# Sending routed rows to their experts two tiles at a time, in half as many steps of the attention

### Which function is being tuned?

```python
x = _layernorm(x + _L0_attn_ref(x, Wq, Wk, Wv, Wp, bp))
x = _layernorm(x + _L0_xattn_ref(ctx_1024, x, conv_w, conv_b, 512, 512, 4))
x = _layernorm(x + _L0_ffn_ref(x, Wg, W1, W2))
# attention, per batch and head
attn = softmax((q * scale) @ k.T); out = attn @ v
# ffn: each expert takes at most N // E = 128 tokens of each batch
expert_inputs = einsum("bnd,bnec->becd", token_inputs, dispatch)
h = gelu(einsum("becd,edh->bech", expert_inputs, W1))
expert_outputs = einsum("bech,ehd->becd", h, W2)
output = einsum("becd,bnec->bnd", expert_outputs, combine)
```

### What does the change do?

`plan` has sends at the early and late places of steps 28 and 29 only, and `send` sends two tiles instead of one, with its three waits once for both. The tail calls it four times instead of eight.

```diff
@@ def plan(self, b, s): early
-                 29: [("send", b, 2)],
-                 30: [("send", b, 4)],
-                 31: [("send", b, 6)]}.get(s, [])
+                 29: [("send", b, 2)]}.get(s, [])
@@ late
                 28: [("send", b, 1)],
-                29: [("send", b, 3)],
-                30: [("send", b, 5)],
-                31: [("send", b, 7)]}.get(s, [])
+                29: [("send", b, 3)]}.get(s, [])
@@
-    def send(self, pool, b, t, sent):
+    def send(self, pool, b, i, sent):
         pool.wait_ge(self.rows_ready, b + 1)
         pool.wait_ge(self.ids_set, b + 1)
         pool.wait_ge(self.consts_set, self.CONSTS)
-        T = self.TB * b + t
-        pool.indirect_dma_start(
-            out=self.xe_dram[:, :], out_offset=bass.IndirectOffsetOnAxis(ap=self.send_to[:, T:T + 1], axis=0),
-            in_=self.x2[:, t, :], in_offset=None).then_inc(sent, 16)
+        for t in range(2 * i, 2 * i + 2):
+            T = self.TB * b + t
+            pool.indirect_dma_start(
+                out=self.xe_dram[:, :], out_offset=bass.IndirectOffsetOnAxis(ap=self.send_to[:, T:T + 1], axis=0),
+                in_=self.x2[:, t, :], in_offset=None).then_inc(sent, 16)
@@ build_tail, gpsimd
-            for t in range(TB):
-                route.send(pool, b, t, late_sent)
+            for i in range(TB // 2):
+                route.send(pool, b, i, late_sent)
```

### What did one profiled run look like?

How to read it: one execution, slowest core, us unless ns; L and a number is a source line. 1 busy time by engine, 2 the same in 40 slices (tenths; PEclk the granted TensorE clock), 3 DMA queues, 4 the chain that set the end, 5 groups by cost and what they waited for, 6 DMA issues and landing times. The chain is left out here.

```text
span 1949.6 us, 30788 instructions
## 1 busy us (share of the span) xinstructions
PE 1855.6 (95%) x11400; PEld 1182.7 (61%) x11400; DVE 1219.9 (63%) x2145; ACT 863.7 (44%) x1118; POOL 1353.7 (69%) x727
## 2 busy tenths in 40 slices
PE   7899999999999999999999999999999989788996
PEld 5555555556665565556665555566655644687886
DVE  5565666666666667666666577666666677534553
ACT  3343444444345543444454443444445433546663
POOL 1688778788578767896678676976687776534453
PEclk9999999999999999999999999999999999888999
DMA  4300000012311000122111000121110102622330
GB/s 146 90 23 17 23 17 23 17 38 78 97 43 40 17 23 17 36 74 87 44 52 31 17 23 23 60 71 50 43 40 18 33 12 82 189 91 87 123 109 33
DMA packets 134223, 104.25 MB, mean 53 GB/s; under 512 B 58172, under 2 KB 120764, under 8 KB 133052
## 3 DMA queue, kind: packets, MB, share of 16 engines
q1 hardware_dynamic: 131004, 93.81, 16.2%
q0 software_dynamic: 3072, 8.46, 1.2%
HBM read 69.15 MB, written 29.43 MB: 51 GB/s over the span
## 5 line engine op out<-in xcount | busy, mean ns | idle before, releaser
L958 POOL TENSOR_TENSOR prob_sum<-prob_sum,probs 128x1024 f32<-128x1024 f32 (+1 forms) x384 | 905.9, 2359 | 201.3 <-ACT probs L1174 169.4
L1230 DVE TENSOR_REDUCE max_of<-spare_ps 128x1 f32<-128x512 f32 x1024 | 656.8, 683 | 345.1 <-PE spare_ps L1053 335.0
L1174 ACT ACTIVATE probs<-score_ps 128x1024 f32<-128x1024 f32 x512 | 502.1, 1025 | 684.9 <-PE score_ps L1074 682.2
L1088 PE MATMUL av_ps<-probs,v 128*64 128x512 f32 x2048 | 487.9, 602 | 3.0 <-ACT probs L1174 1.6
L1088 PEld LDWEIGHTS av_ps<-probs,v 128*64 128x64 f32 x2048 | 129.8, 136 | 241.4 <-issue 221.0
L954 POOL TENSOR_TENSOR prob_sum<-probs 128x1024 f32<-128x1024 f32 (+1 forms) x64 | 150.3, 2349 | 146.8 <-ACT probs L1174 146.8
L1053 PE MATMUL spare_ps<-k_hi,q_hi 64*128 64x512 f32 x1024 | 230.2, 444 | 21.6 <-DVE max_of L1230 20.8
L1053 PEld LDWEIGHTS spare_ps<-k_hi,q_hi 64*128 64x128 f32 x1024 | 98.6, 185 | 225.8 <-issue 189.1
L1074 PE MATMUL score_ps<-q_hi,k_hi 64*128 64x512 f32 x1024 | 210.1, 406 | 1.1 <-DVE o_in L1280 0.9
L1074 PE MATMUL score_ps<-q_hi,k_lo 64*128 64x512 f32 x1024 | 204.1, 394 | 0.0
L1074 PE MATMUL score_ps<-q_lo,k_hi 64*128 64x512 f32 x1024 | 202.9, 392 | 0.0
(11 more groups left out here) (224 smaller groups left out, 2373.9 us busy)
## 6 DMA issues: line engine op xcount, KB each, us to landing
o_transposed<-o_out SPq DMA_DIRECT2D x64, 256.0 KB, 2.1
w_raw<-in_L_ffn_W_dram SPq DMA_DIRECT2D x16, 1024.0 KB, 5.7
o_in<-o_transposed SPq DMA_DIRECT2D x28, 512.0 KB, 4.0
w_raw<-in_L_attn_Wq_dram SPq DMA_DIRECT2D x64, 64.0 KB, 2.3
w_raw<-in_L_attn_Wk_dram SPq DMA_DIRECT2D x64, 64.0 KB, 2.2
wv_raw<-in_L_attn_Wv_dram SPq DMA_DIRECT2D x32, 128.0 KB, 3.0
shift_rows<-neg_rows SPq DMA_DIRECT2D x256, 1.0 KB
x<-in_x_dram SPq DMA_DIRECT2D x4, 1024.0 KB, 5.9
```

The costliest lines, as they stand in the source:

```text
L958: pool.tensor_tensor(out, out, probs[:, n % RING, heads], ALU.add).then_inc(prob_added, 1)
L1088: last = pe.matmul(av_ps[hd * E:(hd + 1) * E, :], v[:, quad % 2, kt, 2 * first_head + hd, :], probs[:, n % RING, hd, :], start=(kt == 0), ...
L1174: act.activation(probs[:, n % RING], score_ps[n % 2][:, :, :], ACT.Exp).then_inc(probs_ready, 1)
L1230: dve.tensor_reduce(max_of[:, u % 2, kh, j, hd:hd + 1], bank[:, :], AX.X, ALU.max).then_inc(pass_read, 1)
```

### How fast was the old version?

| | before |
|---|---|
| time, median of 3 | 1951.35 us (1950.56 to 1953.73) |
| profiled execution: its time, its span | 1951.35 us, 1949.6 us |
| busy: PE, PEld, DVE, ACT, POOL | 95%, 61%, 63%, 44%, 69% |
| additions of the exponentials on POOL (L958) | 905.9 us busy in 384 instructions |
| sends to `expert_rows` (L392) | 32, median 0.988 us each |
| mean granted clock of TensorE | 0.98 |

### What was expected?

The prediction took TensorE to bound the kernel around the change; longer waits of 3.5 + 3.5 + 1.2 us in batches 0, 1 and 2 made +8.2 us, to 1959.5 us, between 1955 and 1963, with slower at 0.85.

### Faster or slower?

Run time went up by 0.66%.

| | before | after |
|---|---|---|
| time, median | 1950.95 us (4 runs, 1949.38 to 1953.73) | 1964.8 us (4 runs, 1963.28 to 1965.84) |
| ratio | | 1.0066, 95% interval 1.0054 to 1.0079 |
| span of the profiled execution | 1949.6 us | 1963.0 us |
| mean granted clock of TensorE | 0.98 | 0.974 |
| busy PE, POOL | 1855.6, 1353.7 us | 1864.4, 1352.3 us |

The changed kernel is 13.9 us slower, where 8.2 us were forecast with a range up to 1963 us. GpSimd's work stayed the same, and TensorE, which has no new work, is busy for 8.8 us more: 4.7 us of that lie around the sends of batches 0 and 1, and 5.1 us in the tail, where the mean granted clock was 0.89 instead of 0.92 and the length grew by 1.1 us only; between the two groups of sends it is 1.5 us less.

A forecast was written before the change was run, and what follows sets the result against it.

The forecast's parts named there:

- TensorE is the bound and waits for GpSimd's last addition: Around batch 0's sends, 792 to 840 us: TensorE, 95% busy over the span, pauses once, 1.63 us, for GpSimd's seventh addition.
- Three more sends delay it by 3.4 to 3.8 us: First send unit of batches 0 and 1: six sends ahead instead of three lengthen TensorE's wait, +3.5 us per batch.
- Batch 2 adds 1.2 us: Batch 2's sum near 1632 us: three sends more, less slack and GpSimd's waiting for ScalarE, leave TensorE about 1.2 us.
- The sum of +8.2 us: Whole kernel: longer waits in batches 0, 1 and 2 add 3.5 + 3.5 + 1.2 us, the tail nothing.
- The prediction's way to the other side: After the sends: later short waits (20.8 us on VectorE's maxima) shrink, ending about 1951 us; within 0.2% had chance 0.12.

### Why was the prediction right in direction and too small?

The main cause of the measured 13.9 us is a wait of TensorE that grew and then cost a second time through the clock. The attention goes in units of one pair of heads and half the queries of a batch. GpSimd adds up a unit's eight tiles of exponentials in seven additions, and a matmul of TensorE that sums the result over the partitions waits for the seventh. The change put six sends of routed rows ahead of that addition in GpSimd's order instead of three. In the changed kernel TensorE waited 5.30 and 5.17 us there in batches 0 and 1 instead of 1.63 and 1.44 us, and behind both waits it ran at half its clock (granted 0.50 instead of 1.00). From the sum ahead of a batch's sends to the sum of the second unit behind it, these stretches of the two batches took 53.95 and 53.30 us instead of 47.65 and 47.50 us: 12.1 us of the 13.4 us by which the profiled spans differ. Of these 12.1 us, 7.4 are the longer waits and 4.7 the clock.

- **TensorE is the bound and waits for GpSimd's last addition: right.** With the same pairs placed so that only two sends stand ahead of it, the kernel took 1.0003 of the time before (0.9992 to 1.0013), with waits of 1.65 and 1.46 us. So neither the pairing nor the back-to-back issue costs anything that can be measured; the order against the last addition does.
- **Three more sends delay it by 3.4 to 3.8 us in each of batches 0 and 1, and nothing is given back: right.** The first sum came 3.73 and 3.69 us later, 1.24 us for each send. The second unit, with two sends fewer ahead of its last addition, gave TensorE nothing back, since TensorE had not been waiting there.
- **Batch 2 adds 1.2 us: right in kind, but the number does not follow from its terms.** The prediction has three sends more (3.4 to 3.8 us), 1.9 us that TensorE had to spare and 1.4 us that GpSimd had been waiting for ScalarE; that leaves 0.1 to 0.5 us, not 1.2. Measured was a wait of 0.48 us, and the stretch grew by 0.7 us. With batch 2 and the tail alone changed the ratio was 1.0008 (0.9999 to 1.0018), and that stretch was again 0.7 us longer.
- **The sum of +8.2 us: this is the step that failed.** Its terms, all of them waits, measured 3.73 + 3.69 + 0.68 = 8.1 us. The term for the clock was missing. A wait was priced at its own length only, as if TensorE went on at full speed behind it. The granted clock fell from 1.00 to 0.50 before the wait had ended and the sum took 1.98 us instead of 1.08. That cost 2.57 and 2.11 us, 4.7 us together. Four throwaway matmuls put ahead of the wait left the sum as late as without them (27.52 us behind the one ahead in both), shortened the idle stretch to 1.84 and 1.67 us, kept the clock at 1.00 and brought this back: the next sum followed after 23.82 and 23.81 us instead of 26.41 and 25.93, and the median fell from 1965.91 to 1961.96 us on the same chip.
- **The prediction's way to the other side, that TensorE's later short waits shrink and absorb the new one: it did not happen.** TensorE's waits for VectorE's maxima were 20.8 us in total before and after.
- **A part of the difference has nothing to do with the sends.** Behind one of these waits, of 2.2 us, between batch 0's sends and batch 1's, the clock fell to 0.50 in the profile of the kernel before and stayed at 1.00 in that of the changed one, and the stretch there took 363.7 us instead of 365.2. It took 363.6 us too with the sends of both batches as before, and 365.1 us with them as after the change and the throwaway matmuls added. Without this 1.5 us the changed kernel's profile would have lain further still from the forecast: in that much the number came out nearer by luck.

The missing term could be estimated from the trace of the kernel before. TensorE's longest wait for the same addition there is one of 4.0 us, early in the attention; its timeline row, and the stretches around it, show the sum slowed and the clock down:

```profile
79.72 1.59 PE L1099 MATMUL spare_ps<-prob_sum,ones 128*64 128x512 f32 x4 [4.00 <-POOL prob_sum L958]
```

```profile
80.00:82.00 2.00, 2.00 (x8) 0.66 (x6) 0.64 (x1) 0.00 (x0) 1.98 (x1) 0.54 0.00 0
82.00:84.00 2.00, 2.00 (x14) 1.56 (x12) 1.36 (x3) 0.24 (x1) 0.00 (x0) 0.61 0.00 0
```

The waits of 1.63 and 1.44 us left the sum at 1.08 us. A forecast that lengthens a wait from 1.6 to 5 us goes past this row, so the row can only hint at the price. At granted clocks of 0.54 and 0.61 the two stretches lost 2 x 0.46 + 2 x 0.39 = 1.7 us of full-speed time, as an estimate. With that for each of two batches the sum would have been 8.2 + 3.4 = 11.6 us, against 13.9 us measured; the clock in fact cost 4.7 us where this estimate has 3.4.

### What carries over to other kernels?

Where a nearly saturated TensorE waits for another engine's last piece of a unit, count what stands ahead of that piece in the other engine's order: work moved ahead of it goes straight into the time, while the one run here that moved a send behind it was neither faster nor slower. When a forecast makes such a wait longer, look in the trace for waits up to the new length and read the granted clock and the matmuls behind it; here it added over half as much again to the waits of batches 0 and 1 (4.7 us on 7.4). Where idleness can't be avoided, a few throwaway matmuls ahead of the wait keep the clock up, but they must end before the awaited work does.

### What did the runs show of the hardware that was not expected?

- The clock was already down behind waits of 2.82 and 2.65 us, with one send more ahead of the last addition than before the change. It stayed at 1.00 behind waits for that addition of 1.44 to 1.84 us. In batch 0, behind 2.82 us, the sum itself took 1.98 us; in batch 1, behind 2.65 us, it still took 1.08 us and the clock fell behind it, at 0.84 in the stretch from 1230 to 1232 us and 0.50 in the next. So the price does not grow evenly with the wait for GpSimd: the part behind the first sum was 1.5 us in each batch for these and 2.1 to 2.6 us for waits of 5.1 to 5.3 us.
- TensorE's three waits of 2.2 us for VectorE's maxima, at the same places of every profile, brought it down in 20 of 24 cases and left it at 1.00 in four; at the second of them, where it fell, the stretch of the kernel took 1.5 us more. What decides was not tested.
- Filler matmuls that all write the same 64 partitions took 0.43 us an instruction at full clock, while the sum, whose two matmuls (four instructions) write one half of 64 partitions each, takes 1.08 us for the four. What makes the difference was not tested; it is why eight fillers were too long.
- An indirect send of 128 rows held GpSimd for 0.96 to 1.16 us in batches 0 and 1 (up to 1.79 us in batch 2), with 0.15 us idle before it behind an addition and 0.30 us behind another send. Three more of them in a row of additions moved the last addition by 3.7 us.
